# A windowed-attention block in fp32: the last head's denominators, the weight splits and the second norm's evictions in another order

### Which function is being tuned?

```python
h = layer_norm(x, ln1_g, ln1_b)                      # then padded and cut into windows
q, k, v = split(win @ qkv_w + qkv_b)                 # 12 heads of 16 channels
attn = softmax(q @ k.T * scale + bias_h + bias_w)    # per head and window, 196 x 196
o = (attn @ v) @ proj_w + proj_b
x2 = x + o
h2 = layer_norm(x2, ln2_g, ln2_b)
out = x2 + gelu(h2 @ mlp_w1 + mlp_b1) @ mlp_w2 + mlp_b2
```

### Which lines change?

Five places change, and all instructions stay, with their operands:

- On DVE, `reciprocal_parts(2)` with its waits moves ahead of `normalise(0, 3)`. It stood behind it.
- On SP, the DMAs of the `rd` rows for k = 2 move ahead of `load_residual(0)`.
- On POOL, each of the two weight splits now also waits for `rden_ready` to reach 3, which is raised at the end of `reciprocal_parts(2)`.
- On PE, `projection_of_eight(1)` is issued at `gi == 4` and `projection_of_eight(0)` at `gi == 5`. It was the other way round. (The first waits for three `normalise` calls, the second for four.)
- In the second norm, ACT no longer waits for DVE's read of bank 7. DVE reads bank 6 first, when ACT has written `h2h`, and bank 7 second, when ACT has written `h2s`. PE's next transposes wait for DVE's reads of the banks, where they waited for its subtractions.

```diff
@@ SP
             sp.wait_ge(rest_shift_in[LAST % 2], 16 * (LAST // 2 + 1))
-            load_residual(0)
             sp.wait_ge(s["rden_ready"], 3)
             for l in range(2):
                 sp.dma_start(rd[4 * l:4 * (l + 1), 1].bitcast(F32), den_parts[:, 2, l]).then_inc(s["rd1_in"], 16)
+            load_residual(0)
             load_residual(1)
@@ POOL
                 pool.wait_ge(*loaded)
+                pool.wait_ge(s["rden_ready"], 3)
                 g.tensor_copy(high[:], w[:]).then_inc(s["w1_split"], 1)
@@ ACT
                 act.wait_ge(s["tp2_done"], 2 * c + 2)
-                act.wait_ge(s["h2f_ready"], 2 * c + 1)
                 a.activation(h2s[0:C - P, c % 2], ps[0:C - P, 7, :], ACT.Identity, scale=vec[0:C - P, G2B:G2B + 1],
@@ DVE
-            for j in range(4):
+            for j in range(3):
                 normalise(0, j)
             for par in range(2):
                 dve.wait_ge(o_in[par], 5 * 16 * (LAST // 2))
             dve.wait_ge(s["ten_den_in"], 16)
             reciprocal_parts(2)
+            normalise(0, 3)
@@ DVE
             def second_channels_lo(c):
 
-                dve.wait_ge(s["tp2_done"], 2 * c + 2)
-                v_.tensor_scalar(h2g[:], ps[0:C - P, 7, :], vec[0:C - P, G2B:G2B + 1], vec[0:C - P, B2B:B2B + 1],
-                                 ALU.mult, ALU.add).then_inc(s["h2f_ready"], 1)
                 dve.wait_ge(s["h2h_ready"], 2 * c + 1)
                 v_.tensor_scalar(h2f[:], ps[:, 6, :], vec[:, G2A:G2A + 1], vec[:, B2A:B2A + 1],
+                                 ALU.mult, ALU.add).then_inc(s["h2f_ready"], 1)
+                dve.wait_ge(s["h2h_ready"], 2 * c + 2)
+                v_.tensor_scalar(h2g[:], ps[0:C - P, 7, :], vec[0:C - P, G2B:G2B + 1], vec[0:C - P, B2B:B2B + 1],
                                  ALU.mult, ALU.add).then_inc(s["h2f_ready"], 1)
                 if c >= 2:
                     dve.wait_ge(s["m1_done"], 6 * (c - 1))
                 dve.wait_ge(s["h2f_ready"], 2 * c + 2)
                 v_.tensor_tensor(h2l[:, c % 2], h2f[:], h2h[:, c % 2], ALU.subtract).then_inc(s["h2l_ready"], 1)
-                dve.wait_ge(s["h2h_ready"], 2 * c + 2)
                 v_.tensor_tensor(h2s[C - P:P, c % 2], h2g[:], h2s[0:C - P, c % 2],
                                  ALU.subtract).then_inc(s["h2l_ready"], 1)
@@ PE
                         elif gi == 4:
+                            projection_of_eight(1)
+                        else:
                             projection_of_eight(0)
-                        else:
-                            projection_of_eight(1)
@@ PE
                     pe.wait_ge(s["h2h_ready"], 2 * c)
-                    pe.wait_ge(s["h2l_ready"], 2 * c)
+                    pe.wait_ge(s["h2f_ready"], 2 * c)
```

### What did one profiled run look like?

The page is one execution under the profiler, slowest core; times in us unless marked ns, Lnnn a source line. Parts: engine busy times, 40 slices in busy tenths (PEclk is TensorE's granted clock), DMA queues, the critical chain, the costliest instruction groups (busy, mean ns, idle before and its releaser), DMA issues.

```text
span 263.1 us, 5440 instructions
## 1 busy us (share of the span) xinstructions
PE 242.9 (92%) x1996; PEld 189.6 (72%) x1996; DVE 166.4 (63%) x453; ACT 133.5 (51%) x240; POOL 115.5 (44%) x180
## 2 busy tenths in 40 slices
PE   7789999999799998999999998949999999999994
PEld 3335578897677776778776765638878889798994
DVE  3997739237878887888879895627996461400010
ACT  2156698336557675676756666520357461604100
POOL 4449775905017665857566772910410490000000
PEclk9999999999799999999999999976999999999999
DMA  5745224786047778676767624371000001000011
GB/s 173 184 110 136 50 58 111 184 200 157 25 116 157 167 183 194 155 170 169 191 165 187 163 54 140 95 235 47 0 2 2 0 0 60 2 30 30 20 43 60
DMA packets 22232, 27.80 MB, mean 106 GB/s; under 512 B 7288, under 2 KB 18410, under 8 KB 22206
## 3 DMA queue, kind: packets, MB, share of 16 engines
q1 hardware_dynamic: 18253, 21.37, 31.0%
q0 software_dynamic: 3424, 5.89, 10.0%
q10 hardware_dynamic: 528, 0.20, 0.3%
HBM read 5.84 MB, written 1.57 MB: 28 GB/s over the span
## 4 chain that ended last, share of the span: by engine, by line
PE 61%; DVE 12%; ACT 9%; DMA 8%; issue 3%; ACTq 2%; POOL 2%; SPq 1%; DVEq 0%; POOLq 0%
PE ps L1472 12%; PE ps L1456 8%; PE ps L1246 6%; PE ps L1312 5%; PE ps L1288 5%; PE ps L1137 5%; DMA kop<-hl 3%; ACT pm L744 3%; DVE bias L931 3%; PE ps L1211 2%; PE ps L1369 2%; PE ps L1356 2%; PE ps L1317 2%; ACTq L724 2%; DMA ot<-osb 2%
## 5 line engine op out<-in xcount | busy, mean ns | idle before, releaser
L950 DVE TENSOR_REDUCE nmax<-ps 98x2 f32<-98x392 f32 x96 | 52.8, 565 | 19.0 <-PE ps L1246 17.3
L744 ACT ACTIVATE pm<-ps 98x784 f32<-98x784 f32 x48 | 39.0, 825 | 16.2 <-PE ps L1288 16.1
L1246 PE MATMUL ps<-kop,qop 126*98 126x196 f32 x192 | 37.3, 279 | 2.3 <-DVE nmax L950 0.9
L1246 PEld LDWEIGHTS ps<-kop,qop 126*98 126x98 f32 x192 | 25.8, 168 | 9.3 <-DVE nmax L950 4.0
L1472 PE MATMUL ps<-w2t,gl 128*128 128x192 f32 x192 | 31.7, 326 | 0.0
L1472 PEld LDWEIGHTS ps<-w2t,gl 128*128 128x128 f32 x192 | 31.4, 190 | 0.3
L816 ACT ACTIVATE gl<-ps,vec 128x512 f32<-128x512 f32 x24 | 16.1, 684 | 29.4 <-PE ps L1456 29.4
L1288 PE MATMUL ps<-qop,kop 128*98 128x196 f32 x192 | 26.6, 262 | 0.0
L1093 DVE TENSOR_TENSOR xn<-ps,xres 128x384 f32<-128x384 f32 x8 | 4.5, 558 | 33.5 <-PE ps L1472 33.5
L955 DVE TENSOR_REDUCE nmax<-ps 120x1 f32<-120x316 f32 x48 | 22.2, 482 | 4.0 <-PE ps L1252 3.0
L1137 PE MATMUL ps<-ht,bias 128*128 128x512 f32 x48 | 21.6, 595 | 2.7 <-DVE ht L866 1.4
(11 more groups left out here) (162 smaller groups left out, 499.1 us busy)
## 6 DMA issues: line engine op xcount, KB each, us to landing
qop<-bias POOLq DMA_DIRECT2D x7, 343.0 KB, 5.7
qop<-hl SPq DMA_DIRECT2D x12, 196.0 KB
kop<-hl SPq DMA_DIRECT2D x12, 196.0 KB
bias<-in_x SPq DMA_DIRECT2D x4, 384.0 KB, 4.6
xres<-in_x SPq DMA_DIRECT2D x4, 384.0 KB, 4.2
out<-xn SPq DMA_DIRECT2D x8, 192.0 KB, 1.9
kop<-kst SPq DMA_DIRECT2D x3, 477.8 KB
ot<-osb POOLq DMA_DIRECT2D x44, 32.0 KB, 2.3
```

What stands on the lines that cost most here:

```text
L744: a.activation(pm[0:HALF, gi], ps[0:HALF, b0:b0 + 2, 0:2 * WIN], ACT.Exp).then_inc(s["exp_done"], 1)
L950: v_.tensor_reduce(nmax[0:HALF, h % 2, 2 * n:2 * n + 2], ps[0:HALF, bank, 0:2 * WIN].rearrange("p (t k) -> p t k", t=2), AX.X, ALU.max, ne ...
L1246: o = mm(ps[0:HALF, bank, WIN * t:WIN * (t + 1)], q[0:R_MAX, WIN * n + HALF * t:WIN * n + HALF * (t + 1)], kk[0:R_MAX, WIN * n:WIN * (n + ...
```

### How fast was the old version?

| | |
|---|---|
| median of 3 runs | 262.92 us (262.45 to 263.22) |
| the profiled execution's own time | 264.93 us |
| its span, first to last instruction | 263.1 us |
| PE busy | 242.9 us, 92% of the span |
| DVE busy | 166.4 us, 63% |
| ACT busy | 133.5 us, 51% |
| POOL busy | 115.5 us, 44% |
| mean granted PE clock | 0.981 |

### What happened to the run time?

Faster: a run takes 1.1% less time than it did.

The changed kernel took 260.28 us (median of 4 runs, 258.60 to 261.81), the kernel before 263.07 us beside it (4 runs); the ratio is 0.9886, with a 95% interval of 0.9839 to 0.9933. Timed a second time, in more rounds, it took 259.49 us (6 runs, 259.10 to 260.92) against 263.92 us (14 runs), 0.9845 (0.9813 to 0.9876). The two intervals overlap. The kernel became faster by 1.1 and 1.6%, that is by 2.8 us in the first set and 4.4 us in the second; the forecast was 4.1. The profiled execution took 260.61 us, with a span of 258.8 us, against 264.93 and 263.1: 4.3 us less.

What follows compares the result with a forecast made beforehand. The prediction took PE's 3.3 us wait for rd and the low clock behind it, then DVE, then PE from 192.06 us as bounds. Gains of 1.94 + 2.2 = 4.1 us gave 258.8 us from 262.92, range 257.9 to 261.3.

Steps and rivals of the forecast that it cites:

- The start of the reciprocals: On DVE, the reciprocal behind one normalise call instead of two: 0.65 us earlier, bounds 0.65 and 0.95 us.
- the upper bound: For the reciprocal's earlier start on DVE: 0.95 us, with the xres load no longer in the denominator transfer's way.
- The splits: DVE lines 968 and 969, cast and subtraction, without POOL's weight splits beside them: 0.75 and 0.54 us gained.
- the rival: POOL wasn't what slowed the splits on DVE; only the order gains, 0.65 us: 262.3 us, chance 0.06.
- The restart: PE starts again behind its wait for rd at 172.8 us instead of 174.72, from 1.94 us gained.
- The clock: Behind PE's wait, PE keeps 2.4 GHz; restart to second addition takes 4.85 us instead of 7.04, gain 2.2 us.
- one case was to hold and the other not: Behind PE's wait: clock stays up, 258.8 us, chance 0.64; or falls all the same, 261.0 us, chance 0.22.
- The term of 2.2 us: Gain from PE's restart to the second addition to xres if the clock stays up; bounds include 0.
- What was put at nothing: Later xres load, POOL's later splits, swapped projections and second norm's reordering were to cost no time.
- that the restart hung on something else: PE's restart depends on something other than the rd landing, so no gain: 262.9 us, chance 0.02.
- Low clock before `hidden(0)` in the longer wait for the transposes: PE idles longer before the second transposes, low clock reaches hidden(0), costing 3.0 us: 264.0 us, chance 0.04.

Runs made afterwards that it cites:

- after: The changed kernel in its first set of runs against the kernel before, with its profiled execution: 260.28 us, ratio 0.9886.
- old_norm_order: The changed kernel with the second norm's evictions and their waits as in the kernel before: 259.93 us, 0.986 of the kernel before.
- old_sp_order: The changed kernel with the first load of xres back ahead of the rd transfers on SP: 259.93 us, 0.985 of the kernel before.
- no_pool_wait: The changed kernel without the wait of POOL's weight splits: 261.98 us, 0.9930 of the kernel before.
- after_again: The changed kernel, unedited, timed again beside the kernel before in five rounds: 259.49 us, 0.9845.
- fill_before_half: The kernel before with 13 filling matmuls in PE's wait for the denominators of heads 8 to 10: 261.40 us, 0.9901 of the kernel before.
- old_dve_order: The changed kernel with reciprocal_parts(2) behind normalise(0, 3) again, the swapped projections kept: 261.14 us, 0.9896 of the kernel before.
- two_queues: The changed kernel with the second of the two rd transfers issued on ScalarE's queue instead of SP's: 260.46 us, 0.9872 of the kernel before.
- before: The kernel before the change, unedited: 263.07 us beside the first set of the changed kernel, 263.92 us beside the second.
- fill_after_less: The changed kernel with 5 filling matmuls in PE's wait: 259.93 us, 0.9851 of the kernel before.
- pool_wait_alone: The kernel before with only the wait of POOL's weight splits added: 261.38 us, 0.9889 of the kernel before.

### Why was the prediction right, and where its sizes were off?

**The start of the reciprocals** was put at 0.65 us. In the profiled execution the reciprocal came 0.35 us earlier (167.49 for 167.84): the denominators landed 3.30 us behind their issue, not 3.2, and DVE waited 0.45 us for them. This transfer varies. In the traces it took 2.5 to 3.3 us from POOL's queue, and counted from the start of the third `normalise` the reciprocal came 0.4 to 1.0 us earlier than in the kernel before (1.70 us behind it there; 1.27 in `after`, 0.74 in `old_norm_order`). The forecast lies inside. That the moved load of `xres` would clear the way for them was the upper bound; `old_sp_order` shows that it clears nothing.

**The splits** were put at 0.75 and 0.54 us. They gained 0.75 and 0.54. `no_pool_wait` shows the cause. What spoke for the rival, a cast of 494 ns away from the weight splits, was POOL too: that cast (151.22 to 151.72) ran beside a memset of POOL (line 593, 151.15 to 151.67).

**The restart** was put at 172.8 and came at 173.05. Counted from the third `normalise`, it came 1.75 us earlier than in the kernel before in this trace, 1.81 in `after_again` and 2.19 in `old_norm_order`; 1.94 was the forecast.

**The clock.** From the restart to the second addition 4.85 us were predicted, and 4.59 measured, give or take 0.01, in every trace without low clock there; the two spreads took 0.66 us, not 0.87. `fill_before_half` shows that idling was the cause of the low clock. What was wrong is that one case was to hold and the other not: both occur. The term of 2.2 us is 2.44 us where the clock stays up, and 1.0 us where it falls for 3.4 us. With the restart that makes 4.2 us in the first trace of the changed kernel, and 2.8 us in the second.

How often each occurs stays open. Behind the waits of 1.1 to 1.8 us in six traces (`after`, `after_again`, `old_sp_order`, `old_norm_order`, `old_dve_order`, `two_queues`) the clock fell in one. The mean granted clock of the executions doesn't tell: it was 0.983 over the 14 of before beside `after_again`, and 0.990 over the 10 of the changed kernel. By (1 - clock) x 2 x span that is 8.8 us of low clock in an execution before and 5.2 us after, but low stretches near 10 us, near 70 us and at the end are in it. With the wait filled it was still 1.8 us in `fill_before_half` and 4.6 in `fill_after_less`. The first four runs gave 2.8 us and the second set 4.4 us, at the two ends of what the two cases allow. Some luck is in how near the second came to 4.1.

**What was put at nothing** cost nothing that could be measured: SP's and the second norm's parts by their experiments, POOL's later splits by the profile (they ended at 174.3, `hidden(0)` started at 187.95), the first load of `xres` by the waits of line 1040, which were for PE and for no transfer. In the second norm's third chunk the size was off. `h2l` and `h2s` were to come up to 0.9 us later, with 6 us in hand. Counted from `hidden(0)`, they came 1.8 us later, since the first subtraction now ran into POOL's additions to `xres` and took 2.36 us instead of 1.26, and 4.3 us were in hand. That rival of this part, a new collision with POOL, wasn't thought of; the margin covered it. The DVE order was worth 0.2 to 0.7 us of PE's wait by `old_dve_order`, in one trace of it, and the 0.65 us put for it lie inside. The swap of the two projections wasn't tried by itself.

**The rivals.** That POOL wasn't the cause fell with `no_pool_wait`; that the restart hung on something else, with the trace. Low clock before `hidden(0)` in the longer wait for the transposes (1.12 us at 182.09 after the change) wasn't seen in any trace.

### What carries over to other kernels?

A short wait can cost twice: by itself, and by the clock behind it. Ask what clock the matmuls behind a wait of PE get, and whether work that can be done at any time (here: weight splits on POOL) sits beside a short chain that ends such a wait. Moving it out of the way with one wait gave half or more of the gain; two of the five parts of this change, undone one at a time, gave nothing that could be measured. And where an order is changed because nobody waits for the work, look what runs beside its new place: here one subtraction came to stand longer beside POOL's work and took 1.1 us more, which only the margin covered.

### What did the runs show of the hardware?

A small DVE instruction beside a POOL instruction was not slowed in proportion; it ended when POOL's ended. In the kernel before, the cast began at 168.42 and ended at 169.37, 0.05 us behind POOL's subtraction (167.49 to 169.32); the subtraction of line 969 ended at 170.17, and POOL's next instruction ended at 170.09. In `no_pool_wait` the same subtraction took 1.74 us in the same way. The reciprocal, of the same size, took 0.55 us beside POOL and without it, and the `normalise` calls, which read PSUM, weren't held either. An estimate from these rows: such a small instruction takes as long as POOL's has left, up to 1.8 us here.

Larger ones ended later than POOL's, nearly as if they had begun only then. After the change the subtraction of 128 x 512, 0.69 us by itself, began 0.04 us behind POOL's third addition to `xres` and ended at 210.37, 0.55 us behind POOL's end at 209.82; the next one, of 64 x 512, also 0.69 us by itself, ended 0.55 us behind POOL's fourth. In the kernel before, the same two ended 0.55 and 0.54 us behind. Beside a memset of POOL the cast was held (494 ns at 151.22, to 0.05 us behind the memset's end) and the subtraction was not (0.22 us at 151.75).

The Trainium skill, "GPSIMD Engine Reference", section "Specifications", names the sharing of the SBUF interfaces, and as the VectorE instructions that it touches those with two SBUF inputs and those in a two-port mode. The trace agrees for the subtractions beside POOL's casts, subtractions and additions, and for the reciprocal, which has one input. The cast has one input too, and no row shows in which mode it ran. It differs beside the memset, where the subtraction, with two inputs, wasn't held; there the measurement decides.

The clock fell behind PE's wait for `rd` where it was 3.32, 2.39, 2.02 and 1.51 us, in one trace each (`before`, `no_pool_wait`, `pool_wait_alone`, `after_again`), for 6.8 us behind the first and 3.4 us behind the others. It did not fall behind it where it was 1.81, 1.59, 1.47, 1.39 and 1.13 us. The waits of 1.51 and 1.59 us are two executions of the same kernel.

The `rd` transfers landed 4.3 to 4.8 us behind the end of line 969, with one queue or two, and with a load of 384 KB before them or not.
